# Key and query projections with tokens on the partitions instead of features

**Trace summary.** The page is one execution under the profiler, slowest core; times in us unless marked ns, Lnnn a source line. Parts: engine busy times, 40 slices in busy tenths (PEclk is TensorE's granted clock), DMA queues, the critical chain, the costliest instruction groups (busy, mean ns, idle before and its releaser), DMA issues.

```text
span 1362.3 us, 33496 instructions
## 1 busy us (share of the span) xinstructions
PE 1237.0 (91%) x9846; PEld 817.8 (60%) x9846; DVE 958.5 (70%) x1835; ACT 721.7 (53%) x1371; POOL 704.1 (52%) x1105
## 2 busy tenths in 40 slices
PE   0678887887999999989999999999999998999995
PEld 0444654443456566657888888888888885444442
DVE  7546574997478999987888788788888874423235
ACT  1224553332444555337777777777777775322223
POOL 4612002553265988767777777777777760000020
PEclk9968998987999999989999999999999999999987
DMA  6200001424955665358778777777777778864001
GB/s 150 100 0 0 1 0 32 153 78 145 310 169 165 185 209 168 87 136 211 217 204 211 209 213 203 211 212 211 211 209 210 204 204 258 240 179 126 1 0 62
DMA packets 152924, 207.55 MB, mean 152 GB/s; under 512 B 16545, under 2 KB 106913, under 8 KB 152610
## 3 DMA queue, kind: packets, MB, share of 16 engines
q1 hardware_dynamic: 133746, 180.86, 47.6%
q10 hardware_dynamic: 19120, 25.96, 6.1%
HBM read 154.33 MB, written 52.43 MB: 152 GB/s over the span
## 4 chain that ended last, share of the span: by engine, by line
PE 79%; DVE 8%; issue 5%; ACT 2%; SPq 2%; POOL 1%; DMA 1%; POOLq 1%; ACTq 0%; DVEq 0%
PE psum L1632 14%; PE psum L1769 12%; PE psum L1819 12%; PE psum L1740 12%; PE psum L1754 8%; PE psum L1697 2%; PE psum L1772 2%; PE psum L1490 2%; PE psum L1752 1%; PE psum L1535 1%; PE psum L1622 1%; DVE ab L1263 1%; DVE ab L1264 1%; PE psum L1742 1%; PE psum L1509 1%
## 5 line engine op out<-in xcount | busy, mean ns | idle before, releaser
L1352 DVE CUSTOM_DVE_ANT_0 prob<-psum,mask,nrow 128x544 f32<-128x544 f32 x256 | 199.5, 780 | 88.5 <-PE psum L1742 86.4
L647 POOL TENSOR_SCALAR prob<-prob,ri 128x544 f32<-128x544 f32 x256 | 184.7, 722 | 105.1 <-DVE ri L1359 95.9
L1632 PE MATMUL psum<-x,w 128*128 128x512 f16 x960 | 226.2, 387 | 1.4 <-DVE vo L1303 1.4
L1740 PE MATMUL psum<-kring,q 128*128 128x512 f16 x768 | 222.5, 380 | 3.1 <-POOL kring L612 1.2
L947 ACT ACTIVATE phi<-psum 128x512 f16<-128x512 f32 (+1 forms) x256 | 166.5, 651 | 103.2 <-PE psum L1754 103.0
L1769 PE MATMUL psum<-phi,vring 128*128 128x128 f16 x2048 | 206.7, 219 | 2.3 <-DVE plo L1365 1.7
L1365 DVE TENSOR_TENSOR plo<-psum,phi 128x512 f16<-128x512 f32 (+1 forms) x256 | 193.7, 757 | 12.8 <-ACT phi L947 4.5
L939 ACT ACTIVATE prob<-prob,mx 128x544 f32<-128x544 f32 x256 | 191.8, 749 | 7.1 <-DVE mx L1352 0.5
L612 POOL COPY kring<-KT 128x256 f32 x512 | 189.9, 404 | 10.8 <-issue 3.4
L1769 PE MATMUL psum<-plo,vring 128*128 128x128 f16 x1024 | 184.7, 219 | 0.0
L1769 PEld LDWEIGHTS psum<-phi,vring 128*128 128x128 f16 x2048 | 168.1, 98 | 2.6 <-ACT phi L947 1.9
(11 more groups left out here) (276 smaller groups left out, 2128.7 us busy)
## 6 DMA issues: line engine op xcount, KB each, us to landing
vring<-vc_s SPq DMA_DIRECT2D x512, 128.0 KB, 3.0
q_s<-stage SPq DMA_DIRECT2D x16, 1024.0 KB, 5.7
o_s<-oring SPq DMA_DIRECT2D x32, 512.0 KB, 2.6
q<-q_s SPq DMA_DIRECT2D x31, 512.0 KB, 3.2
oland<-o_s SPq DMA_DIRECT2D x8, 1792.0 KB, 12.6
KT<-in_vc ACTq DMA_DIRECT2D x32, 256.0 KB, 2.9
vc_s<-KT ACTq DMA_DIRECT2D x32, 256.0 KB, 3.2
wland<-in_wqT SPq DMA_DIRECT2D x8, 1024.0 KB, 8.7
```

Source lines behind the costliest of these rows:

```text
L647: pool.tensor_scalar(prob[:, slot, :], prob[:, slot, :], ri[:, slot:slot + 1], PSCALE, ALU.mult, ALU.mult).then_inc(s_pn, 1)
L1352: dve.tensor_tensor_reduce(out=prob[:, slot, :], in0=score(k), in1=mask[:, k // 8 % 2, :], scale=nrow[:, k // 8 % 2, group(k):group(k) + 1 ...
L1632: mm = pe.matmul(out, lhsT=lhsT, rhs=rhs, start=(k == 0 and a + b == 0), stop=(k == KC - 1 and a == 1))
L1740: pe.matmul(s[:, 0:LC].rearrange("p (a c) -> p a c", c=S), lhsT=q, rhs=kring16[:, par, 0:NPP, l, S * g:S * g + S], start=m == 0, stop=m == 2)
```

**Starting point.**

| what | us |
|---|---|
| median of 3 runs (lowest to highest) | 1366.93 (1366.33 to 1367.98) |
| the profiled execution's own time | 1364.12 |
| its span in the profile | 1362.3 |
| busy in the span: TensorE / VectorE / ScalarE / GpSimd | 1237.0 / 958.5 / 721.7 / 704.1 |
| mean granted TensorE clock, share of full speed | 0.959 |

**Computes.**

```python
q = einsum('bsd,ed->bse', x, Wq).reshape(bsz, seqlen, HQ, D)   # HQ = 32 heads of D = 128
k = einsum('bsd,ed->bse', x, Wk).reshape(bsz, seqlen, HK, D)   # HK = 8
q = _rope(_rmsnorm(q, q_norm_w), pos)      # t * rsqrt(mean(t*t) + EPS) * w, then
k = _rope(_rmsnorm(k, k_norm_w), pos)      # [t1*cos - t2*sin, t2*cos + t1*sin]
...
scores = einsum('bqhd,bkhd->bhqk', q, k_all) * SCALE
```

**Change tried.** Key and query tiles are projected as value tiles are: 128 tokens on the partitions, 512 features (four heads) along the free axis. The sine and cosine tables are built in the same layout, half as wide, with the frequencies and norm weights turned into rows by TensorE. The rotation reads the other 64 columns instead of the other 64 partitions. The squares of two heads are summed by ScalarE as it squares them, those of the other two by VectorE. A key's inverse norm is multiplied in as a column value. After the addition TensorE transposes the four heads into PSUM, and the fp16 parts are taken from there. The query loops of ScalarE and VectorE are unrolled. The cut diff:

```diff
+            sp.dma_start(pkb[:, :], t["packb"]).then_inc(s_pkb, 16)      # now ahead of x
 ...
-            pool.wait_ge(s_tab, 4)
 ...   (ScalarE)
-                act.activation(turns[:, n, :], turns[:, n, :], ACT.Sin).then_inc(s_al, 1)
+                act.activation(trig[:, n], trig[:, n], ACT.Sin).then_inc(s_al, 1)
+            # the copies to wbc and tapw now stand behind the encoder's loop
 ...
+            def squares(out, n, sums):
+                for r in range(2):
+                    act.activation(out[:, D * r:D * r + D], bank(n % 4)[:, D * r:D * r + D], ACT.Square, scale=1 / WSCALE,
+                                   accum_out=sums[:, r:r + 1]).then_inc(s_sq, 1)
+                act.activation(out[:, 2 * D:], bank(n % 4)[:, 2 * D:], ACT.Square, scale=1 / WSCALE).then_inc(s_sq, 1)
             def key_rms(n):
-                act.wait_ge(s_ss, n + 1)
-                act.activation(kms[:, n, :], bank(6 + n % 2)[:, 0:4], ACT.Sqrt, bias=eps_qk[:, :]).then_inc(s_kr1, 1)
+                act.wait_ge(s_red, n + 1)
+                act.wait_ge(s_sq, 3 * n + 3)
+                act.activation(kms[:, n, :], kms[:, n, :], ACT.Sqrt, bias=eps_qk[:, :], scale=1.0 / D).then_inc(s_kr1, 1)
             def key_high(n):
-                act.wait_ge(s_kn, n + 1)
-                act.activation(ko16[h][:, :, 0, g, :], by_batch(ab[:, n % 4, 0, :]), ACT.Copy).then_inc(s_eh, 1)
+                act.wait_ge(s_turn, n + 1)
+                act.activation(ko16[h][:, 4 * m:4 * m + 4, 0, 4 * c:4 * c + 4, :], turned_heads(n), ACT.Copy).then_inc(s_eh, 1)
 ...   (query_high likewise; in the query loop:)
-                    act.activation(sqr[m % 2][:, :, r, :], by_batch(bank(n % 4)), ACT.Square, scale=1 / WSCALE).then_inc(s_sq, 1)
+                    if at >= 2:
+                        act.wait_ge(s_red, KTILES + at - 1)
+                    squares(qsq[n % 2], n, qss[:, at, :])
 ...   (VectorE)
-            def rotate(tile, slot, h, tab):
-                dve.tensor_tensor(ab[:, slot, 0, :], tile, tabs[:, tab, sl], ALU.mult)
-                dve.tensor_tensor(ab[0:64, slot, 1, :], tile[64:P], tabs[64:P, tab + 1, sl], ALU.mult)
-                dve.tensor_tensor(ab[64:P, slot, 1, :], tile[0:64], tabs[0:64, tab + 1, sl], ALU.mult).then_inc(s_ab, 1)
+            def rotate(n, tab):
+                m, x, out = n % TILES, heads(bank(n % 4)), [heads(ab[:, n % 4, c, :]) for c in range(2)]
+                at = tabs[:, tab, D * m:D * m + D]
+                dve.tensor_tensor(out[0], x, bc(at, 1, [P, REP, D]), ALU.mult)
+                for lo in (0, 64):
+                    at = tabs[:, tab + 1, D * m + lo:D * m + lo + 64]
+                    ins = dve.tensor_tensor(out[1][:, :, lo:lo + 64], x[:, :, 64 - lo:D - lo], bc(at, 1, [P, REP, 64]), ALU.mult)
+                ins.then_inc(s_ab, 1)
+            def sum_squares(src, sums):
+                dve.tensor_reduce(sums[:, 2:4], src[:, 2 * D:].rearrange("p (r d) -> p r d", d=D), AXX, ALU.add).then_inc(s_red, 1)
-            def key_diagonal(n): ...
             def normalise_key(n):
-                dve.tensor_tensor(ab[:, n % 4, 0, :], ab[:, n % 4, 0, :], bank(4 + n % 2), ALU.mult).then_inc(s_kn, 1)
+                dve.wait_ge(s_kr1, n + 1)
+                dve.reciprocal(kms[:, n, :], kms[:, n, :]).then_inc(s_kr2, 1)
+                ...
+                dve.tensor_tensor(x, x, bc(kms[:, n, :], 2, [P, REP, D]), ALU.mult).then_inc(s_kn, 1)
+            for n in range(KTILES + 2):
                 if n < KTILES:
+                    dve.wait_ge(s_sq, 3 * n + 3)
                     if n >= 4:
-                        dve.wait_ge(s_po, n - 3)
+                        dve.wait_ge(s_turn, n - 3)
+                    rotate(n, 2)
+                    sum_squares(ksq[n % 2], kms[:, n, :])
 ...
-                    key_diagonal(n - 1)
+                    normalise_key(n - 1)
 ...   (queries, unrolled)
+            for at in range(QTURNS * QTILES):
+                n, slot = at % QTILES, 4 + at // WTILES
+                dve.wait_ge(s_sq, 3 * (KTILES + at) + 3)
+                if at >= 4:
+                    dve.wait_ge(s_turn, KTILES + at - 3)
+                rotate(n, 0)
+                sum_squares(qsq[n % 2], qss[:, at, :])
+                if at >= 2:
+                    query_low(at - 2)
+                if at % WTILES == 1 and slot < len(WSLOTS) - 1:
+                    split_weights(slot + 1, slot + 1)
 ...   (before the attention)
+            def place_norms(q):
+                for r in range(REP):
+                    dve.tensor_copy(nrq[S * r:S * r + S, :].rearrange(...)[:, q], qss[S * q:S * q + S, :, :].rearrange(...)[:, r])
+            place_norms(0)
             cached_mask(0, 0)
             for n in range(4):
                 masked_scores(n, 0, n)
+            for q in range(1, BPT):
+                place_norms(q)
 ...   (TensorE)
-            def key_squares(n): ...        # 4 products with a 128 x 1 column
-            def spread_key_scale(n): ...   # 1 product with the diagonal
-            def query_squares(i, m, part): ...
+            def turn_heads(n, at, ready):
+                pe.wait_ge(ready, at + 1)
+                if not isinstance(at, int) or at >= 4:
+                    pe.wait_ge(s_po, at - 3)
+                for r in range(REP):
+                    mm = pe.transpose(bank(4 + n % 4)[:, P * r:P * r + P], ab[:, n % 4, 0, D * r:D * r + D], G("ident"))
+                mm.then_inc(s_turn, 1)
+            def projected(slot, n):
+                m = n % TILES
+                project(bank(n % 4), lambda k, a, b: (x16[:, a, k, P * m:P * m + P], w16[:, slot, b, k, :]))
 ...   (keys; queries likewise, with s_add)
+                projected(n // WTILES, n)
                 if n >= 2:
-                    spread_key_scale(n - 2)
+                    turn_heads(n - 2, n - 2, s_kn)
```

More of the change, by code:

```diff
@@ L146, in encoder_attention_memory @@
                 wbc = sb(s1, "wbc", [P, DCONV + 1])
+                cols = sb(s1, "cols", [P, 3, P])
+                place = sb(s1, "place", [P, TILES])
+                trig = sb(s1, "trig", [P, 2, TILES, 64])
                 with ExitStack() as st:
@@ L353, in turned, with heads, turned_heads @@
             return psum[:, 4 + u:6 + u, :].rearrange("p a n -> p (a n)")[:, 0:LC + P * u]
+        def heads(ap):
+            return ap.rearrange("p (r d) -> p r d", d=D)
+        def turned_heads(n):
+            return bank(4 + n % 4).rearrange("p (r b s) -> p b r s", r=REP, s=S)
         def by_batch(ap):
@@ L361, in encoder_attention_memory @@
         ko16 = [half_stage[h].rearrange("p (b l g s) -> p b l g s", l=2, g=HK, s=S) for h in range(2)]
-        sqr = [stage[:, n, :].rearrange("p (b r s) -> p b r s", r=REP, s=S) for n in range(2)]
         qo16 = [stage[:, 2 + n, :].bitcast(F16).rearrange("p (b l r s) -> p b l r s", l=2, r=REP, s=S) for n in range(2)]
         ksq = [vo[:, n, :] for n in range(2)]
-        diag = [vo[:, 2 + n, :].rearrange("p (a c) -> p a c", c=P) for n in range(2)]
+        qsq = [stage[:, 0, WCOLS * n:WCOLS * n + WCOLS] for n in range(2)]
         vo16 = [vo[:, n, :].bitcast(F16).rearrange("p (l n) -> p l n", l=2) for n in range(4)]
@@ L730, in _ @@
                                by_batch(bank(6)), ACT.Gelu, bias=A("bdown")).then_inc(s_xm, 1)
+            act.wait_ge(s_wz, 4)
+            for h in range(2):
+                rows = slice(BCROWS * h, BCROWS * h + 3 * DST)
+                act.activation(wbc[rows, 0:DCONV], A("convbc", 3 * DST), ACT.Copy).then_inc(s_al, 1)
+                act.activation(wbc[rows, DCONV:], A("convbbc", 3 * DST), ACT.Copy).then_inc(s_al, 1)
+            act.wait_ge(s_pkb, 16)
+            for n in range(DCONV):
+                act.activation(tapw[:, n, :], G("ident"), ACT.Copy, scale=A("convx")[:, DCONV + n:DCONV + n + 1]).then_inc(s_al, 1)
             def split_weights(n, par):
@@ L848, in _ @@
                 if n >= 2:
-                    act.wait_ge(s_ss, n - 1)
-                act.activation(ksq[n % 2], bank(n % 4), ACT.Square, scale=1 / WSCALE).then_inc(s_sq, 1)
+                    act.wait_ge(s_red, n - 1)
+                squares(ksq[n % 2], n, kms[:, n, :])
+                if n >= 1:
+                    key_rms(n - 1)
+                if n >= 2:
+                    key_high(n - 2)
                 if n % WTILES == 1:
                     split_weights(n // WTILES + 1, n // WTILES + 1)
[L853 to L856, removed]
                 cache_high(n)
             key_rms(KTILES - 1)
-            for n in range(KTILES - 3, KTILES):
+            for n in range(KTILES - 2, KTILES):
                 key_high(n)
-            act.wait_ge(s_ss, KTILES)
-            act.wait_ge(s_kb, KTILES)
+            act.wait_ge(s_red, KTILES)
             for n in range(VTILES):
@@ L880, in query_high @@
             def query_high(i, n):
[L882 to L886, removed]
+                h, m, at = n // 4 % 2, n % 4, QTILES * i + n
```

(169 more changed lines are left out.)

42 lines of the change are left out of this document (11 added, 31 removed).

**Outcome.** New time over old: 0.9533, so faster.

The changed kernel takes 1303.1 us (median of 4 runs, 1301.79 to 1304.87) against 1367.03 us before (4 runs, 1366.33 to 1367.98). The ratio is 0.9533, with a 95% interval from 0.9516 to 0.9549: 63.9 us less. The two profiled executions have spans of 1362.3 and 1303.1 us, 59.2 us apart (single executions, so this need not equal the difference of the medians).

| stretch of TensorE's program | before, us | after, us | difference |
|---|---|---|---|
| start to first key product | 236.2 | 228.3 | -7.9 |
| first key to first value product | 98.9 | 70.0 | -28.9 |
| first value to first query product | 45.0 | 45.5 | +0.5 |
| first query product to end of the last | 218.2 | 194.1 | -24.1 |
| to the first score product | 6.6 | 6.5 | -0.1 |

A forecast was written before the change was run, and what follows sets the result against it. VectorE was taken to bound the key stage and TensorE the query stage, with the other engines close. Keys 17 us, queries 10 us, the rest about zero: 1366.9 - 27, about 1340 us, with 8 chances in 10 for 1322 to 1357.

The forecast's parts named there:

- the two stages: Key stage paced by VectorE, 5.66 us per tile; query stage paced by TensorE, 3.40 us per tile.
- The step that failed most: Query stage: tile falls from 3.40 to 3.22 us, not 3.09, with four engines near 3 us; 58 tiles gain 10 us.
- GpSimd keeps its work: Query stage: GpSimd, at 2.99 us per 3.40 us tile, gets no relief from the change.
- the 2.9 us allowed: Query stage: VectorE's busy time per tile falls only from 3.09 to about 2.9 us.
- the forecast was 17 us: Key stage: VectorE saves about 1.2 us per tile over 16 tiles, 19 us, of which 17 are counted.
- the diagonal matrix: Key stage: VectorE's diagonal build, 1.52 us, goes.
- the 0.5 us allowed for: Key stage: scaling by a column instead of PSUM may cost 0.5 us more, since it reads SBUF only.
- the two half rotations: Key stage: two 64-row rotations of 0.69 us become two of 256 elements, an estimated 0.4 us each.
- about zero together with the norms: Start and attention: smaller table work waiting for a transpose, earlier identity load, norm copies and dropped trailing squares: together about zero.
- table work: Start of the kernel: the table work gets smaller but now waits for a transpose; part of the about-zero sum.
- The strongest way to the other side: Clock falls in key stage, eating its gain; query tiles stretch to 3.55 us: 1377 us. Slower overall: chance 0.12.

**Why the prediction was wrong.**

The prediction had 27 us; the kernel gained 63.9 us, and the traces differ by 59.2 us. The direction and the two stages were right. Three sizes were not, all on the same side.

The step that failed most is in the query stage. It said that TensorE alone would go from 3.40 to about 3.09 us per tile, but that VectorE, ScalarE and GpSimd, each near 3 us, would hold the tile at 3.22 us, since "GpSimd keeps its work": 10 us. Measured was 3.03 us per tile and 24.1 us. The worry was sound for the old operations. With half of the squares' products left out, so that TensorE alone was relieved, the tile averaged 3.25 us and the kernel gained 7.3 us. What the step missed is that GpSimd's busy time per tile, 2.99 us, was in part a wait for VectorE. VectorE's subtraction for the low part used to read two SBUF operands and now reads one from PSUM, and so it no longer excludes GpSimd's addition: 1798 ns became 1269 ns with the same work. VectorE too fell further than the 2.9 us allowed, from 3.09 to 2.58 us, and ScalarE was never near 3 us: it was busy for 1.71 us per tile before and 2.09 after. With that one operand put back into SBUF, the changed kernel lost 29.7 us; it is then the subtraction that waits, and VectorE's list fills the tile. With half of the squares left out and the operand taken from PSUM, the old kernel gained 13.8 us, 6.5 us of it through the operand. By the traces, the query stage's 24.1 us are 10.2 us from TensorE's shorter tile alone, 7.7 us more from the operand, and 6.2 us that were not tried apart.

The Trainium skill, "SBUF — State Buffer", section "Who interferes with whom", states the rule: a VectorE instruction with two SBUF inputs contends with a GpSimd instruction that reads SBUF, the first to start holds the shared port for its whole length, and the other waits. The traces agree in both orders. Where VectorE's subtraction starts 0.04 us ahead, the addition takes 1.77 us; where the addition starts 0.17 us ahead, it takes 1.26 us and the subtraction 1.65 us instead of 0.68.

In the key stage the forecast was 17 us, from VectorE's list, 1.2 us shorter per tile. The pacing engine was right: with one more VectorE operation per key tile, the tile grew by 0.37 us, and VectorE's list by 0.38 us. The term was mis-sized: the tile went from 5.66 to 3.76 us, 1.9 us less, and the stage from 98.9 to 70.0 us, 28.9 us. The forecast counted 1.5 us for the diagonal matrix that VectorE no longer builds, and that was right as a saving, though only about 0.7 us of it was work and the rest a wait for GpSimd's addition. That wait passed on to the scaling of the key tile by its norm, which went from 0.67 to 1.45 us, more than the 0.5 us allowed for. But the subtraction of the low part, which the forecast left out and which took 0.98 us in the chain before, became 0.68 us without a wait, and the two half rotations fell from 1.37 to 0.74 us, where the forecast had 0.8. The order of TensorE's program at the end of the stage was not in the forecast either: with the last squares and spreads of the norms moved behind the first value tiles, the old kernel gained 5.4 us by the medians and 3.3 us in the traces.

The start was put at about zero together with the norms, and gained 7.9 us up to the first key product. Moving the eleven ScalarE copies behind the encoder's loop, alone, gave 7.5 us by the medians: they waited 6.15 us for the identity's load, and the encoder's first activation stood behind them in ScalarE's order. The diff showed the move; the forecast read it as table work. The norms' copies were not tried alone; the attention stage that begins with them is 2.4 us longer.

So the main causes of the outcome are VectorE's shorter list in the key stage (28.9 us, some 5 to 6 us of it from TensorE's order), TensorE's shorter tile in the query stage, made usable by the end of VectorE's exclusion of GpSimd (24.1 us: 10.2 by itself, 7.7 with the exclusion gone, 6.2 not explained), and ScalarE's order at the start (7.9 us). The strongest way to the other side, TensorE at its lower clock in the key stage, came in a few tiles only: the granted clock of the stage was 0.93, where it had been 0.90 before.

One thing stays open. With half of the squares left out and the operand in PSUM, the query stage takes 200.3 us and not 194.1, although most tiles return after 2.95 us and not 3.03. TensorE's waits between these products come to 8.1 us, the longest of them 5.7 us near the end of the first loop turn, and the tile behind that one, at a granted clock of 0.59, took 2 us longer than the others. In the changed kernel no wait of TensorE between query products is above 0.9 us. At that loop turn ScalarE stood idle for 6.7 us in the old kernel and for 8.2 us in this version of it; in the changed kernel its longest idle time between query tiles is 4.3 us. Whether the unrolled loops of ScalarE and VectorE or the shorter rotation make the difference was not tried.

**What to carry to other kernels.**

Before taking the duration of a VectorE or GpSimd operation from a row, look in the timeline at what the other engine does in that time: here, with two SBUF operands, the duration was work plus a wait, the wait fell to whichever operation started second, and taking one operand from PSUM removed it. When several engines stand close to the pacing one, price the change on each of them, waits included, and not on the pacing engine alone. And read every moved line of a diff as a change of an engine's order: a copy that waits for a load holds everything behind it on its engine.

**What the runs showed of the hardware.**

VectorE and GpSimd excluded each other for nearly the whole of an instruction: the addition that came second waited 0.50 us (1.77 less 1.27) of the 0.65 us that the subtraction still ran, and the subtraction that came second 0.97 us (1.65 less 0.68) of the addition's 1.09 us. A 128 x 512 operation of VectorE with two SBUF operands took 0.68 us where it started ahead of GpSimd's, and 1.22, 1.45 and 1.65 us where it came second; GpSimd's addition took 1.27 us ahead or beside a PSUM read, and 1.64 to 1.78 us behind. Four fp32 transposes of 128 x 128 cost TensorE 0.44 us between fp16 products (3.03 less 2.59 us), against 0.79 us (3.40 less 2.61) for the eight instructions of the squares that they replaced.
